# x normalised in columns on VectorE instead of rows on GpSimd and transposes on TensorE, from the fourth pair of sequences on

### What does this kernel compute?

```python
def _ln(x):
    m = x.mean(-1, keepdims=True)
    v = x.var(-1, keepdims=True)
    return (x - m) * jax.lax.rsqrt(v + 1e-05)

mod = t @ Wm + bm
shift_a, scale_a, gate_a, shift_ff, scale_ff, gate_ff = jnp.split(mod, 6, axis=-1)
y_mod = _ln(y) * (1 + scale_a[:, None]) + shift_a[:, None]
a_y = _s5(y_mod, ...)      # Bu = u @ B_bar (64 complex states); scan over time; 2 Re(xs C) + D_diag * u
y = y + gate_a[:, None] * a_y
scale_c, shift_c = jnp.split(t @ Wc + bc, 2, axis=-1)
y_norm = _ln(y) * (1 + scale_c[:, None]) + shift_c[:, None]
y_mod = y_norm * (1 + scale_ff[:, None]) + shift_ff[:, None]
h = jax.nn.gelu(y_mod @ W1 + b1)          # 256 -> 1024
ff_y = h @ W2 + b2                        # 1024 -> 256
return y + gate_ff[:, None] * ff_y
```

### What does the change do?

For groups 0 to 2 nothing changes in what is computed. From group 3 (`G0`) on the two terms of each token, 1/std and -mean/std, are made on GpSimd, written to DRAM (`terms`) and read back to all 128 partitions (`spread`). VectorE then scales and centres the columns of x: two operations for each sequence, both of 128 partitions x 512 columns, into the memory that held the normalised rows (`xc`). `high_u` and `low_u` read these columns in SBUF; the skip term goes from ScalarE to GpSimd (`lay_skip`); `normalise_x` and `turn_x` are no longer called for these groups. The rows of x are laid so that four tokens in a row lie on one partition, and have four buffers instead of five. The order of the stages is changed on all engines, for this and where the operations would wait.

```diff
-    XR = 5
+    XR = 4
+    G0 = 3
...
+        xc = xn[:, :, :].rearrange("p (d q) c -> p d (q c)", d=ND)
...
+            def spread_terms(g):
+                sp.wait_ge(off_a_made, g - G0 + 1)
+                sp.dma_start(terms[g - G0].rearrange("v p t -> p v t"), terms_a[:, :, :]).then_inc(terms_out, 16)
+                sp.wait_ge(terms_out, 16 * (g - G0 + 1))
+                if g > G0:
+                    sp.wait_ge(xc_made, SEQ * (g - G0))
+                sp.dma_start(spread[:, :, :], terms[g - G0].rearrange("v p t -> v (p t)").partition_broadcast(P))\
+                  .then_inc(terms_spread, 16)
...
                 pool.tensor_tensor(rstd_a[:, :], var_a[:, :], minus_half[:, :], ALU.pow).then_inc(rstd_a_made, 1)
+                if g >= G0:
+                    pool.wait_ge(rstd_a_made, u + 1)
+                    pool.tensor_tensor(off_a[:, :], neg_a[:, :], rstd_a[:, :], ALU.mult).then_inc(off_a_made, 1)
...
+            def lay_skip(g, i):
+                s = SEQ * g + i
+                pool.wait_ge(xc_made, s + 1 - SEQ * G0)
+                pool.wait_ge(ex_made, s + 1 - SEQ)
+                for d in range(ND):
+                    last = pool.tensor_scalar(skip[:, d, slot(s)], xc[:, d, slot(s)], of(skip_scale, d, s),
+                                              of(skip_shift, d, s), ALU.mult, ALU.add)
+                last.then_inc(skip_laid, 1)
...
+            def over_features(v, i):
+                return spread[:, v, slot(i)].unsqueeze(1).to_broadcast([P, ND, L])
...
+            def scale_x(g, i):
+                s = SEQ * g + i
+                if i == 0:
+                    dve.wait_ge(xt_loaded[g], 16)
+                    dve.wait_ge(terms_spread, 16 * (g - G0 + 1))
+                if g == G0:
+                    dve.wait_ge(xn_turned, SEQ * G0)
+                else:
+                    dve.wait_ge(skip_laid, s + 1 - SEQ - SEQ * G0)
+                dve.tensor_tensor(xc[:, :, slot(s)], y[:, g, :, slot(s)], over_features(0, i), ALU.mult).then_inc(xc_scaled, 1)
...
+            def centre_x(g, i):
+                s = SEQ * g + i
+                dve.wait_ge(xc_scaled, s + 1 - SEQ * G0)
+                dve.tensor_tensor(xc[:, :, slot(s)], xc[:, :, slot(s)], over_features(1, i), ALU.add).then_inc(xc_made, 1)
...
             for k in range(3, NG + 3):
                 stats_of_x(k, 0)
-                low_h(k - 3, 4)
+                stats_of_x(k, 1)
+                rotate_sin(k)
                 rotate_cos(k - 1, 1)
-                rotate_sin(k)
                 make_drive(k)
-                stats_of_x(k, 1)
                 scan(k)
                 low_h(k - 3, 5)
                 low_h(k - 3, 6)
                 back_cos(k)
                 back_sin(k)
                 make_state(k)
+                low_h(k - 3, 7)
                 high_state(k)
                 low_state(k)
                 low_v(k - 2, 0)
                 low_v(k - 2, 1)
                 add_skip(k - 1, 1)
-                low_h(k - 3, 7)
                 make_y1(k - 1, 0)
+                make_y1(k - 1, 1)
+                scale_x(k, 0)
+                scale_x(k, 1)
                 make_out(k - 3)
-                make_y1(k - 1, 1)
                 low_h(k - 2, 0)
+                centre_x(k, 0)
+                centre_x(k, 1)
+                stats_of_y1(k - 1, 0)
+                stats_of_y1(k - 1, 1)
                 low_u(k, 0)
+                low_u(k, 1)
                 low_h(k - 2, 1)
                 low_h(k - 2, 2)
-                low_u(k, 1)
                 rotate_cos(k, 0)
-                stats_of_y1(k - 1, 0)
-                stats_of_y1(k - 1, 1)
                 low_h(k - 2, 3)
                 add_skip(k, 0)
+                low_h(k - 2, 4)
...
-            for k in range(3, NG + 2):
+            for k in range(3, NG + 3):
+                f2(k - 3, 6)
+                f2(k - 3, 7)
+                sum_states(k - 1, 0)
+                sum_states(k - 1, 1)
+                f1(k - 2, 0)
                 f1(k - 2, 1)
-                turn_x(k, 0)
-                f1(k - 2, 2)
                 turn_y1(k - 1, 0)
                 turn_y1(k - 1, 1)
+                f1(k - 2, 2)
+                f1(k - 2, 3)
                 f2(k - 2, 0)
-                turn_x(k, 1)
-                f1(k - 2, 3)
+                f1(k - 2, 4)
+                f1(k - 2, 5)
                 sum_drive(k, 0)
-                f1(k - 2, 4)
+                sum_drive(k, 1)
                 f2(k - 2, 1)
-                sum_drive(k, 1)
-                f1(k - 2, 5)
+                turn_yn(k - 1, 0)
+                f1(k - 2, 6)
                 f2(k - 2, 2)
-                f1(k - 2, 6)
-                turn_yn(k - 1, 0)
                 f2(k - 2, 3)
                 f1(k - 2, 7)
                 turn_yn(k - 1, 1)
                 f2(k - 2, 4)
                 f2(k - 2, 5)
-                f2(k - 2, 6)
-                sum_states(k, 0)
-                f1(k - 1, 0)
-                f2(k - 2, 7)
-                sum_states(k, 1)
...
+    later = a["x"][6:].reshape(-1, P, 2, 2 * D).transpose(0, 2, 1, 3).reshape(-1, P, 2 * D)
+    xr = np.concatenate([xr[:6], later])
```

More of the change, by code:

```diff
@@ L29, with cond_seq_kernel @@
 SCALE_A, SHIFT_A, GATE_A, SHIFT_F, SCALE_F, GATE_F, SCALE_C, SHIFT_C = range(0, 16, 2)
-def cond_seq_kernel(nc, pk_in, bt_in, cab_in, wall_in, xr_in, xt_in, w1_in, w2_in, out):
+def cond_seq_kernel(nc, pk_in, bt_in, cab_in, wall_in, xr_in, xt_in, w1_in, w2_in, terms, out):
     NB, L, D = 16, 256, 256
@@ L116, in cond_seq_kernel @@
         neg_a, neg_b = sb("neg_a", [P, NT]), sb("neg_b", [P, NT])
-        rstd_a, rstd_b = sb("rstd_a", [P, NT]), sb("rstd_b", [P, NT])
+        terms_a = sb("terms_a", [P, 2, NT])
+        rstd_a, off_a = terms_a[:, 0, :], terms_a[:, 1, :]
+        rstd_b = sb("rstd_b", [P, NT])
+        spread = sb("spread", [P, 2, GT])
         off_b = sb("off_b", [P, NT])
         xn = sb("xn", [P, NT, D])
+        xc = xn[:, :, :].rearrange("p (d q) c -> p d (q c)", d=ND)
         yn = sb("yn", [P, NT, D])
@@ L201, in cond_seq_kernel @@
         xn_turned = sem("xn_turned")
+        off_a_made = sem("off_a_made")
+        terms_out = sem("terms_out")
+        terms_spread = sem("terms_spread")
+        xc_scaled, xc_made = sem("xc_scaled"), sem("xc_made")
+        skip_laid = sem("skip_laid")
         u_high = sem("u_high")
@@ L290, in load_rows @@
             def load_rows(k, g, i0, i1):
-                if g >= XR:
+                if XR <= g < XR + G0:
                     sp.wait_ge(xn_made, TS * SEQ * (g - XR + 1))
+                elif g >= XR + G0:
+                    sp.wait_ge(stats_a_made, SEQ * (g - XR + 1))
                 sp.dma_start(xs[:, g % XR, i0 * TS:i1 * TS, :].rearrange("p (s j) d -> p s (j d)", j=TS),
@@ L310, in load_w2, with store @@
                 sp.dma_start(w2[:, half], w2_in[:, half]).then_inc(w2_loaded[i], 16)
+            def spread_terms(g):
[6 more added lines that the diff above has]
+                  .then_inc(terms_spread, 16)
+            def store(s):
+                sp.wait_ge(out_made, s + 1)
+                sp.dma_start(out[s // SEQ, :, :, slot(s)], y[:, s // SEQ, :, slot(s)]).then_inc(stored, 16)
             load_rows(0, 0, 0, 1)
@@ L329, in _ @@
                 load_columns(g)
-            for s in range(NB - SEQ):
-                sp.wait_ge(out_made, s + 1)
-                sp.dma_start(out[s // SEQ, :, :, slot(s)], y[:, s // SEQ, :, slot(s)]).then_inc(stored, 16)
+            for g in range(NG - 1):
+                if g + G0 < NG:
+                    spread_terms(g + G0)
+                store(SEQ * g)
+                store(SEQ * g + 1)
             for d in range(ND):
@@ L353, in rstd_of_x @@
                 pool.wait_ge(var_a_made, seqs(u))
+                g = u - 1
+                if g > G0:
+                    pool.wait_ge(terms_out, 16 * (g - G0))
                 pool.tensor_tensor(rstd_a[:, :], var_a[:, :], minus_half[:, :], ALU.pow).then_inc(rstd_a_made, 1)
+                if g >= G0:
+                    pool.wait_ge(rstd_a_made, u + 1)
+                    pool.tensor_tensor(off_a[:, :], neg_a[:, :], rstd_a[:, :], ALU.mult).then_inc(off_a_made, 1)
             @of_group
@@ L364, in normalise_x @@
                                        ALU.add, ALU.mult).then_inc(xn_made, 1)
+            @of_group
+            def lay_skip(g, i):
[6 more added lines that the diff above has]
+                last.then_inc(skip_laid, 1)
             @of_unit
@@ L467, in _ @@
             normalise_x(2, 0)
[L468 to L471, removed]
+            normalise_x(2, 1)
+            rstd_of_y1(2)
+            add_last_bias(0, 0)
+            add_last_bias(0, 1)
+            for k in range(3, NG + 2):
+                add_last_bias(k - 2, 0)
                 rstd_of_x(k + 1)
-                add_last_bias(k - 3, 0)
-                normalise_x(k, 0)
+                rstd_of_y1(k)
+                lay_skip(k, 0)
+                add_last_bias(k - 2, 1)
```

(58 more changed lines are left out.)

### Where does the old version spend its time?

The page is one execution under the profiler, slowest core; times in us unless marked ns, Lnnn a source line. Parts: engine busy times, 40 slices in busy tenths (PEclk is TensorE's granted clock), DMA queues, the critical chain, the costliest instruction groups (busy, mean ns, idle before and its releaser), DMA issues.

```text
span 257.0 us, 3909 instructions
## 1 busy us (share of the span) xinstructions
PE 249.7 (97%) x1268; PEld 206.8 (80%) x1268; DVE 195.2 (76%) x464; ACT 182.8 (71%) x344; POOL 97.7 (38%) x139
## 2 busy tenths in 40 slices
PE   6899999999999999999999999999999999999994
PEld 5878676888888888888888888888888888888882
DVE  4799999899877995799759976998678966335222
ACT  2389998698678965899289947895689746745530
POOL 4227319135902592059403870359018004500000
PEclk9869999999999999999999999999999999999999
DMA  6999900600020002000010002000200020002002
GB/s 199 418 401 397 358 11 0 234 16 0 3 82 0 3 1 82 0 4 0 33 49 3 0 0 85 1 0 0 84 0 0 0 82 3 1 0 84 0 0 82
DMA packets 9331, 17.44 MB, mean 68 GB/s; under 512 B 864, under 2 KB 5088, under 8 KB 9184
## 3 DMA queue, kind: packets, MB, share of 16 engines
q1 hardware_dynamic: 8880, 16.78, 17.8%
q10 hardware_dynamic: 432, 0.43, 0.5%
HBM read 13.01 MB, written 4.19 MB: 67 GB/s over the span
## 4 chain that ended last, share of the span: by engine, by line
PE 81%; DVE 9%; issue 5%; POOL 2%; DMA 1%; ACT 1%; DVEq 0%; POOLq 0%; ACTq 0%
PE ps_ff L1090 12%; PE ps_ff L1092 11%; PE ps_ff L1091 11%; PE ps_h L1090 11%; PE ps_h L1092 11%; PE ps_h L1091 11%; PE ps_q L1184 2%; PE ps_q L1174 2%; PE ps_p L1090 2%; PE ps_p L1092 2%; PE ps_p L1091 2%; PE ps_p L1135 2%; DMA pk<-in_pk 1%; DVE y L600 1%; DVE stats_a L492 1%
## 5 line engine op out<-in xcount | busy, mean ns | idle before, releaser
L891 ACT ACTIVATE h<-ps_h,pk 128x512 f32<-128x512 f32 x64 | 44.3, 692 | 47.3 <-PE ps_h L1092 46.6
L639 DVE TENSOR_TENSOR hl<-h,hh 128x512 fp32r<-128x512 f32 x64 | 43.4, 689 | 17.3 <-ACT hh L892 17.3
L1090 PE MATMUL ps_ff<-hh,w2l 128*128 128x512 f32 x128 | 52.1, 407 | 0.2 <-DVE hl L639 0.2
L1090 PE MATMUL ps_h<-vh,w1l 128*128 128x512 f32 x128 | 51.7, 404 | 0.1
L1092 PE MATMUL ps_h<-vh,w1h 128*128 128x512 f32 x128 | 50.3, 393 | 0.0
L1092 PE MATMUL ps_ff<-hh,w2h 128*128 128x512 f32 x128 | 50.2, 392 | 0.0
L1091 PE MATMUL ps_h<-vl,w1h 128*128 128x512 f32 x128 | 50.0, 391 | 0.0
L1091 PE MATMUL ps_ff<-hl,w2h 128*128 128x512 f32 x128 | 49.9, 389 | 0.0
L892 ACT ACTIVATE hh<-ps_h,pk 128x512 fp32r<-128x512 f32 x64 | 44.2, 691 | 0.0
L374 POOL TENSOR_TENSOR var_b<-mv_b,ln_eps 128x4 f32<-128x4 f32 x7 | 3.5, 499 | 85.0 <-DVE mv_b L614 85.0
L1092 PEld LDWEIGHTS ps_h<-vh,w1h 128*128 128x128 f32 x128 | 24.1, 188 | 5.6
(11 more groups left out here) (162 smaller groups left out, 462.1 us busy)
## 6 DMA issues: line engine op xcount, KB each, us to landing
y<-in_xt SPq DMA_DIRECT2D x8, 512.0 KB, 11.1
xs<-in_xr SPq DMA_DIRECT2D x7, 512.0 KB, 12.2
out_y<-y SPq DMA_DIRECT2D x14, 256.0 KB, 2.5
wall<-in_wall SPq DMA_DIRECT2D x1, 1280.0 KB, 12.0
w<-in_w SPq DMA_DIRECT2D x2, 512.0 KB, 10.2
y<-in_w SPq DMA_DIRECT2D x2, 512.0 KB, 13.5
wall<-in_wall SPq DMA_DIRECT2D x3, 256.0 KB, 6.8
xs<-in_xr SPq DMA_DIRECT2D x2, 256.0 KB, 4.5
```

Source lines behind the costliest of these rows:

```text
L639: dve.tensor_tensor(hl[:, f % HS, :], h[:, f % HS, :], hh[:, f % HS, :].bitcast(F32), ALU.subtract)\
L891: act.activation(h[:, f % HS, :], ps_h[:, f % 2, :], ACT.Gelu_apprx_tanh, bias=vec(V_B1 + f))
L1090: pe.matmul(dst, wl, ah, start=start, stop=False)
```

### How long did it take before?

| what | value |
|---|---|
| time, median of 3 (lowest to highest) | 258.07 us (257.61 to 258.58) |
| the profiled execution's own time / its span | 258.85 us / 257.0 us |
| TensorE busy | 249.7 us, 97% |
| VectorE busy | 195.2 us, 76% |
| ScalarE busy | 182.8 us, 71% |
| GpSimd busy | 97.7 us, 38% |
| chain that ended last | TensorE 81%, VectorE 9%, issue 5%, GpSimd 2% |
| mean granted TensorE clock | 0.986 |

### Faster or slower?

The edit saved 0.85% of the run time.

The kernel after the change takes 256.02 us (255.67 to 256.14, 4 runs), beside 258.22 us for the kernel before in the same runs: ratio 0.9915, 95% interval 0.9893 to 0.9938. That is 2.2 us less. The profiled execution has a span of 254.3 us, where that of before had 257.0 us.

A forecast was written before the change was run, and what follows sets the result against it. The prediction took TensorE to bound the kernel wherever the change acts: 258.07 us, less 4.4 us for the transposes, plus 1.5 us of stalls, gives 255.2 us, range 253.0 to 259.5.

The forecast's parts named there:

- TensorE sets the period, and 0.88 us of it go per group: From group 3 on, TensorE bounds; dropping two 0.44 us transpose blocks frees 0.88 us per group, period 26.6 us.
- VectorE's new load just fits: VectorE gains four operations, 2.7 us per group, on 23.3 of 27.5 us busy, giving 26.0 of 26.6 us.
- the other side: VectorE becomes the bound, keeping 2.0 us waits: five groups at 28.0 us, time 260.5 us; chance of slower 0.20.
- the waits left over: Present waits of VectorE are filled nearly completely; about 0.3 us per group stays as stalls, added as 1.5 us.
- the round trip of the terms: The terms' way through DRAM has some 10 us between the statistics of x and their use.

### Why was the prediction right, and which of its steps were not?

**The main cause.** The kernel got 2.2 us faster (258.22 to 256.02 us) since TensorE, which in the kernel before was busy without a gap from 50 us to the end of its work, no longer turns the normalised x of five groups: ten blocks of four transposes at 0.44 us each, 4.4 us in all. About a third of it was given back once: for the first converted group VectorE stood 2.97 us for the terms 1/std and -mean/std, which GpSimd had made late, and TensorE stood 1.19 us behind it. Both parts were measured by themselves. With the transposes put back as work that nothing waits for, the changed kernel took 260.3 us, 4.3 us more. With the terms of that first group made ahead of six bias additions on GpSimd instead of behind them, it took 254.34 us, 1.7 us less, and so 3.8 us less than the kernel before.

**That TensorE sets the period, and 0.88 us of it go per group.** Right. The period, from the transposes of y1 of one group to those of the next, fell from 27.51 to 26.68 us, by 0.83. It also holds in the old order of the stages: with three of four of these transposes left out there, the kernel took 255.08 us, 3.1 us less, and its period fell by 0.63 us for six transposes.

**That VectorE's new load just fits.** Right, with both terms of its sum too large. The prediction counted four operations at their duration of 0.68 us, 2.7 us per group, and arrived at 26.0 of 26.6 us. Measured were 24.8 of 26.68 us, from 22.86 of 27.51 before: 2.0 us more. The 23.3 us that it took for the load before came from two windows of 25 us, which don't hold whole groups; a whole period holds 22.86 us. And of the 2.7 us, the four operations show 2.57 (two in a row show 1.28 to 1.29 us, not 1.36, as the second starts before the first has ended), while the rest of VectorE's work became some 0.6 us shorter, 0.4 us of it in two instructions on the state (see the last section). That it has room was shown by leaving out the two centring operations: VectorE was busy 1.05 us less per group, and the time stayed at 256.23 us and the period at 26.68. How little room was shown by the opposite: with four more such operations per group VectorE was busy 27.05 us, the period rose to 28.05 us and the time to 263.8 us. So the forecast of the other side (a period of 28.0 us and 260.5 us in all, if VectorE became the bound) had a mechanism that exists; the change stayed 2.2 us of VectorE's work per group short of that run.

**That the waits left over cost 0.3 us in each of five groups, 1.5 us.** Wrong, and its total agreed by luck: no row stood behind the 0.3 us. In the steady periods the profile shows no wait of TensorE at all; the whole 1.5 us lie in one period, which took 28.19 us instead of 26.7. The step that failed is the one on the round trip of the terms: it gave them "some 10 us between the statistics of x and their use". In the first converted group there were 12.4 us from the statistics (58.4 us) to the time when VectorE was free for the scaling (70.8 us), and it wasn't enough. The way took 15.3 us, to 73.76: GpSimd's additions of the bias until 63.5, its four small operations until 67.35, 3.0 us for the write of 4 KB, and 3.4 us for the broadcast. The prediction looked at the distance on VectorE only, and not at the queue that the maker of the terms, GpSimd, had in front of them. In a later period the same round trip fits: statistics at 114.2 us, write at 118.4, broadcast issued at 120.0 and some 3.5 us on its way, use at 125.6 us, with 2 us to spare. The Trainium skill, "DMA: Bandwidth & Descriptors", section "Rules for kernel authors", advises to issue a DMA early and to wait on it late; the trace agrees in both directions, with 2.97 us of wait where the write of the terms was issued at 67.4 us, and none where GpSimd made them first and it was issued at 61.1 us.

**The sum.** 258.07 - 4.4 + 1.5 = 255.2 us was forecast, and 256.02 measured. In the trace the difference of the spans is 2.7 us (257.0 to 254.3), and it adds up. The five periods from the first to the sixth set of transposes of y1 took 137.10 us before and 134.89 us after, 2.21 us less. Nine of the ten blocks fall into them (nine times 0.44 is 3.96 us); the first period took back 1.5 us, and the rest, some 0.2 us, was not traced further. The tenth block (0.44 us) stands ahead of these periods, a start earlier by 0.3 us adds to it, and 0.25 us are lost behind them: 0.5 us together. (The first transposes of y1 come 2.11 us earlier; 1.4 us of that are six matmuls of the feed-forward part, which stood in front of them before and stand behind them now, and are left out of this count at both ends.) The gap between 2.7 us of span and 2.2 us of measured median is within the interval of the ratio, which is 1.2 us wide.

**What stays open.** The change also laid four tokens in a row on one partition and took one buffer of rows away. This was not tried by itself; no wait for rows of x stands in either trace where TensorE is full. The new order without the columns wasn't run by itself either. The run with the transposes put back, 2.1 us slower than the kernel before, bounds it: it had as much work on TensorE as the kernel before, and its late start (its first period took 29.45 us beside 27.55) accounts for 1.9 of the 2.1 us, so that the order shows no gain of its own. With the late start mended, 3.8 of the 4.4 us were gained; where the other 0.6 us are is not shown, and the interval of that time is 1.1 us wide.

### What carries over to other kernels?

Where one engine is busy without a gap, count the instructions that go by the time they take in the stream, from the start of one to the start of the next, times their number; this gave 4.4 us here, and putting them back cost 4.3. Then read where the replacement's inputs are made: an operation moved to an engine with room still waits for a small value that another engine must make and a transfer must carry, and that value belongs at the front of its maker's queue, above all in the first group, where the queue still holds work of the old order. Before adding to the second busiest engine, take its busy time per period and not its idle time in the waits: here 24.8 of 26.68 us did not lengthen the period, and 27.05 us made the changed kernel 8 us slower.

### What did the runs show of the hardware?

Two of VectorE's instructions on the state took longer while GpSimd worked in SBUF. Before, GpSimd normalised and added at that time, and the timeline of VectorE shows

```profile
119.30 0.59 DVE L586 CAST state_h<-state 128x512 fp32r<-128x512 f32 x1
119.93 0.92 DVE L591 TENSOR_TENSOR state_l<-state,state_h 128x512 fp32r<-128x512 f32 x1
```

while GpSimd's normalisation beside them took 1.36 us each, where the same operation took 0.54 us elsewhere:

```profile
119.61 2.72 POOL L363 TENSOR_SCALAR xn<-xs,neg_a,rstd_a 128x256 f32<-128x256 f32 x2
...
124.17 1.08 POOL L363 TENSOR_SCALAR xn<-xs,neg_a,rstd_a 128x256 f32<-128x256 f32 x2
```

After the change GpSimd is idle there, and the same two instructions on VectorE show

```profile
120.82 0.42 DVE L660 CAST state_h<-state 128x512 fp32r<-128x512 f32 x1
121.28 0.69 DVE L665 TENSOR_TENSOR state_l<-state,state_h 128x512 fp32r<-128x512 f32 x1
```

The kernel before has one such pair with GpSimd idle, in its last group, and there they are as short:

```profile
201.67 0.43 DVE L586 CAST state_h<-state 128x512 fp32r<-128x512 f32 x1
202.13 0.69 DVE L591 TENSOR_TENSOR state_l<-state,state_h 128x512 fp32r<-128x512 f32 x1
```

In the run in which GpSimd made the first converted group's terms ahead of the bias additions, one single pair fell beside these additions, and took 0.62 and 0.84 us; all later ones took 0.42 and 0.69. The Trainium skill, "GPSIMD Engine Reference", section "Specifications", has GpSimd's SBUF interfaces shared with VectorE, with contention for instructions of two SBUF inputs or in a two-port mode. For the subtraction, which reads two inputs from SBUF, the trace agrees: 0.69 against 0.92 us. So moving the normalisation off GpSimd gave VectorE back 0.4 us per group in these two instructions, which is a part of why its load rose by 2.0 and not by 2.7 us.

A write of the 4 KB of terms took from 1.6 us (issued at 118.39 us in the kernel after) to 3.9 us (issued at 61.11 us in the run with the terms made first) until the next transfer, which waits for it, was issued; in the first converted group it took 3.0 us. The broadcast of the same 4 KB to 128 partitions (512 KB) took 3.3 to 4.1 us in the kernel after: the small write can cost almost as much time as the large read.
